# Low-part subtractions on GpSimd: pieces of 256 columns against one instruction per tile, in a fused attention and FFN layer

## The edit

Each of the four subtractions becomes one instruction over the whole tile: 4 pieces become 1 for `GL`, `XL` and `WOL`, and 2 become 1 for `DL`. The elements, their order among the other GpSimd work, and the semaphores are the same.

```diff
-LO_COLS = 256
             def split_gu(i, raw, slot):
                 pool.wait_ge(S["gu_hi"], i + 1)
-                for k in range(2 * NC * P // LO_COLS):
-                    cols = slice(k * LO_COLS, (k + 1) * LO_COLS)
-                    last = nc.gpsimd.tensor_tensor(GL[:, slot, cols], gu_raw[:, raw, cols], GH[:, slot, cols].bitcast(F32), ALU.subtract)
-                last.then_inc(S["gu_lo"], 1)
+                nc.gpsimd.tensor_tensor(GL[:, slot, :], gu_raw[:, raw, :], GH[:, slot, :].bitcast(F32), ALU.subtract).then_inc(S["gu_lo"], 1)
             def split_wd(i, slot):
                 pool.wait_ge(S["wd_hi"], i + 1)
                 at = bass.ds(i, 1)
-                for k in range(C // LO_COLS):
-                    cols = slice(k * LO_COLS, (k + 1) * LO_COLS)
-                    last = nc.gpsimd.tensor_tensor(DL[:, at, cols].rearrange("p o n -> p (o n)"), wd_raw[:, slot, cols],
-                                                   DH[:, at, cols].rearrange("p o n -> p (o n)").bitcast(F32), ALU.subtract)
-                last.then_inc(S["wd_lo"], 1)
+                nc.gpsimd.tensor_tensor(DL[:, at, :].rearrange("p o n -> p (o n)"), wd_raw[:, slot, :],
+                                        DH[:, at, :].rearrange("p o n -> p (o n)").bitcast(F32), ALU.subtract).then_inc(S["wd_lo"], 1)
             def x_lo(n):
                 pool.wait_ge(S["xh"], n)
-                for c in range(NC):
-                    last = nc.gpsimd.tensor_tensor(XL[n % 2][:, c, :], XR[n % 2][:, c, :], XH[n % 2][:, c, :].bitcast(F32), ALU.subtract)
-                last.then_inc(S["xl"], 1)
+                nc.gpsimd.tensor_tensor(XL[n % 2][:, :, :], XR[n % 2][:, :, :], XH[n % 2][:, :, :].bitcast(F32), ALU.subtract).then_inc(S["xl"], 1)
             def wo_lo(u):
                 w, c, n = UNITS[u]
                 pool.wait_ge(S["w_hi"], u + 1)
-                for k in range(n * C // LO_COLS):
-                    at, cols = c + k * LO_COLS // C, slice(k * LO_COLS % C, k * LO_COLS % C + LO_COLS)
-                    last = nc.gpsimd.tensor_tensor(WOL[:, at, cols], w_raw[:, w, at, cols], WOH[:, at, cols].bitcast(F32), ALU.subtract)
-                last.then_inc(S["wo_lo"], 1)
+                nc.gpsimd.tensor_tensor(WOL[:, c:c + n, :], w_raw[:, w, c:c + n, :], WOH[:, c:c + n, :].bitcast(F32), ALU.subtract).then_inc(S["wo_lo"], 1)
```

## The computation

```python
def reference(x, wq, wk, wv, wo, w_gate, w_up, w_down):
    q, k, v = (x @ w.T for w in (wq, wk, wv))        # 32 heads of 16
    q, k = rotary(q), rotary(k)
    p = softmax(causal(q @ k.T * 16 ** -0.5))
    x = layernorm(x + (p @ v) @ wo.T)
    xf = x / 128.0
    inter = silu(xf @ w_gate.T) * (xf @ w_up.T)
    inter_q = trunc(clip(inter * 128, -128, 127))    # to int8
    down = inter_q @ w_down.T
    return layernorm(x + trunc(clip(down * 128, -128, 127)))
```

## Baseline

| Quantity | Value |
|---|---|
| time, median of 3 runs | 368.27 us |
| profiled execution: its own time / its span | 366.66 us / 364.9 us |
| TensorE busy | 344.4 us (94%) |
| DVE busy | 255.0 us (70%) |
| ScalarE busy | 202.4 us (55%) |
| GpSimd busy, instructions | 181.1 us (50%), 266 |
| chain that ended last | PE 76%, DVE 7%, POOL 6% |
| `GL` pieces (L355) | x44, 32.3 us busy, mean 764 ns |
| `DL` pieces (L363) | x22, 19.1 us busy |
| `XL` pieces (L370), `WOL` pieces (L378) | x8, 5.6 us busy; x8, 5.6 us busy |
| 250 to 340 us: TensorE / DVE / GpSimd busy | 89.62 / 50.58 / 27.99 us |

### Profiler output for the unedited kernel

How to read it: one execution, slowest core, us unless ns; L and a number is a source line. 1 busy time by engine, 2 the same in 40 slices (tenths; PEclk the granted TensorE clock), 3 DMA queues, 4 the chain that set the end, 5 groups by cost and what they waited for, 6 DMA issues and landing times.

```text
span 364.9 us, 6834 instructions
## 1 busy us (share of the span) xinstructions
PE 344.4 (94%) x2236; PEld 262.2 (72%) x2236; DVE 255.0 (70%) x896; ACT 202.4 (55%) x323; POOL 181.1 (50%) x266
## 2 busy tenths in 40 slices
PE   8998889999999979979999999999999999999992
PEld 5785556767776647756766688888888888878881
DVE  5847977888699786977556587786455455457876
ACT  5897858959587764875545534654345444321230
POOL 5478656947767574974547312390444433021011
PEclk9999999999999999999999999999999999999998
DMA  7959988493756759769002200232222001001111
GB/s 253 386 113 204 201 127 150 92 208 69 141 75 112 166 92 240 90 132 281 10 7 85 98 1 0 59 99 75 86 86 61 26 29 31 0 0 60 57 57 57
DMA packets 79983, 37.56 MB, mean 103 GB/s; under 512 B 68688, under 2 KB 73168, under 8 KB 79952
## 3 DMA queue, kind: packets, MB, share of 16 engines
q1 hardware_dynamic: 77072, 35.08, 42.0%
q10 hardware_dynamic: 2880, 2.10, 2.7%
HBM read 17.24 MB, written 2.10 MB: 53 GB/s over the span
## 4 chain that ended last, share of the span: by engine, by line
PE 76%; DVE 7%; POOL 6%; ACT 4%; issue 4%; DMA 2%; ACTq 1%; POOLq 0%; DVEq 0%
PE bank L976 8%; PE bank L977 7%; PE bank L978 7%; PE st_pair L977 5%; PE st_pair L978 5%; PE st_pair L976 5%; PE s_pair L976 5%; PE s_pair L978 5%; PE s_pair L977 5%; PE bank L1103 5%; DVE SM L765 3%; PE st_pair L1086 3%; PE bank L1214 3%; PE bank L1215 3%; DMA QT<-MT 2%
## 5 line engine op out<-in xcount | busy, mean ns | idle before, releaser
L765 DVE CUSTOM_DVE_ANT_0 SM<-s_pair,K 128x128 bf16<-128x128 f32 (+1 forms) x172 | 52.3, 351 | 21.1 <-PE s_pair L1071 20.6
L556 ACT ACTIVATE PTS<-st_pair 128x768 f32<-128x768 f32 x64 | 51.8, 809 | 26.1 <-PE st_pair L1087 25.2
L355 POOL TENSOR_TENSOR GL<-gu_raw,GH 128x256 fp32r<-128x256 f32 x44 | 32.3, 764 | 49.6 <-ACT GH L596 49.5
L402 POOL TENSOR_SCALAR_AFFINE_SELECT PTS<-PTS 128x512 f32<-128x512 f32 x64 | 41.0, 647 | 9.2 <-ACT PTS L556 9.1
L687 ACT ACTIVATE f_a<-f_c 128x512 f32<-128x512 f32 x22 | 13.9, 633 | 53.7 <-DVE f_c L901 53.7
L765 DVE CUSTOM_DVE_ANT_0 SM<-bank,K 128x128 bf16<-128x128 f32 x84 | 26.4, 351 | 10.7 <-PE bank L1071 10.6
L1086 PE MATMUL st_pair<-QT 113*128 113x256 bf16 x128 | 28.3, 274 | 4.5 <-ACT PTS L556 4.4
L384 POOL TENSOR_TENSOR RQ<-RQ,QS 128x256 f32<-128x256 f32 x32 | 22.9, 716 | 19.2 <-ACT QS L530 18.6
L363 POOL TENSOR_TENSOR DL<-wd_raw,DH 128x256 fp32r<-128x256 f32 (+1 forms) x22 | 19.1, 890 | 24.5 <-ACT DH L600 24.5
L976 PE MATMUL st_pair<-YH,GH 128*128 128x512 f32 x80 | 31.2, 390 | 0.0
L977 PE MATMUL st_pair<-YL,GH 128*128 128x512 f32 x80 | 31.1, 389 | 0.0
(11 more groups left out here) (154 smaller groups left out, 942.4 us busy)
## 6 DMA issues: line engine op xcount, KB each, us to landing
gu_raw<-wgu SPq DMA_DIRECT2D x11, 512.0 KB, 3.8
w_raw<-wqkvo SPq DMA_DIRECT2D x6, 512.0 KB, 8.9
wd_raw<-wd SPq DMA_DIRECT2D x11, 256.0 KB, 2.9
RES<-x SPq DMA_DIRECT2D x4, 512.0 KB, 5.6
out<-o SPq DMA_DIRECT2D x7, 256.0 KB, 2.0
XR<-xT SPq DMA_DIRECT2D x3, 512.0 KB, 5.1
w_raw<-wqkvo ACTq DMA_DIRECT2D x4, 256.0 KB, 4.6
QT<-QS SPq DMA_TRANSPOSE x64, 3.3
```

The lines of the kernel that those rows point to most:

```text
L355: last = nc.gpsimd.tensor_tensor(GL[:, slot, cols], gu_raw[:, raw, cols], GH[:, slot, cols].bitcast(F32), ALU.subtract)
L402: nc.gpsimd.affine_select(own, own, [[0, 4], [1, P]], ALU.is_ge, zero, base=0, channel_multiplier=-1).then_inc(S["cut"], 1)
L556: nc.scalar.activation(PTS[:, r:r + 2, 0:SW], st_pair[:, :, 0:SW], ACT.Sigmoid, scale=-1.0).then_inc(S["pr"], 1)
L765: last = nc.vector.tensor_tensor_reduce(out=SM[:, (2 * p + half) % 3, cols], in0=bS[(2 * p + half) % 3][:, cols], in1=above, scale=1.0, sc ...
```

## Measured

New time over old: 1.0095, so slower.

| Quantity | Before | After |
|---|---|---|
| time, median | 367.84 us (14 runs, 366.66 to 369.16) | 370.76 us (14 runs, 369.81 to 373.31) |
| ratio of the times, 95% interval | | 1.0095 (1.0077 to 1.0113) |
| span of the profiled execution | 364.9 us | 368.7 us |
| GpSimd busy, instructions | 181.1 us, 266 | 170.9 us, 210 |
| DVE busy | 255.0 us | 258.3 us |

The kernel became about 1% slower, although GpSimd has 10.2 us less to do. The page of the kernel after begins with the span and the busy time of each engine; of its forty slices, two rows show PE's busy share and the granted clock in tenths.

A forecast was written before the change was run, and what follows sets the result against it. TensorE was taken to set the time in the FFN loop, where the change acts most. From 368.27 us, 0.4 us off the chain and 0.2 us of longer DVE holds gave 368.1; forecast 368.0 us, range 366.2 to 370.3.

The forecast's parts named there:

- TensorE sets the time in the FFN loop, and GpSimd's savings there are hidden: FFN loop, where the change acts most: TensorE busy 89.62 of 90 us, GpSimd only 27.99.
- 56 fixed parts of 94 ns, 5.3 us of GpSimd's time: 56 removed GpSimd instructions each save a fixed 94 ns, estimated from two memsets: 5.3 us of 181.1, nearly all beside TensorE.
- At most 0.4 us leaves the chain: Chain that ended last: one four-piece GL block loses 0.28 us, one DL pair 0.09 us; at most 0.4 us gained.
- A DVE tensor_scalar waits for the GpSimd instruction that runs, and would wait for the whole of a longer one: Beside GpSimd: tensor_scalar takes 0.43 us alone, 0.88 inside the DL pair; whole instructions last 1.66 (DL), up to 2.9 (GL).
- In the attention loop six long instructions (four for the gate and up weights, two for x) could catch DVE, 0.2 us in all: Attention loop: four whole GL and two whole XL could hold a tensor_scalar, adding 0.2 us to the path in all.
- Only a tensor_scalar was looked at: FFN and attention loops: the longer hold was estimated from DVE tensor_scalar durations, 0.43 us alone and 0.88 inside DL.
- The strongest way to the other side: DVE's lateness reaches TensorE, 374 us: Attention loop: six holds of most of 2.8 us each delay TensorE 1 us or so; 0.06 for slower by over 1%.

## Looking back

### Why the prediction was wrong

The prediction was 368.0 us, no change, with a range of 366.2 to 370.3 us. Measured were 370.76 us against 367.84 us before, a ratio of 1.0095 (1.0077 to 1.0113). The time lies 0.5 us above the range, and the kernel became slower, clear of the noise, where no change was forecast.

**The main cause.** Two GpSimd instructions, the subtractions for the output weights' low part, ran back to back from 33.0 to 37.75 us, 2.37 us each in place of eight of about 0.7 us. Two small DVE instructions of 16 columns, which write `MP`, the pieces of the score maxima, and take 0.17 us each while GpSimd is idle, met them and took 1.00 and 2.29 us. DVE resumed 2.6 us late, TensorE waited 2.74 us for the maxima of the scores, and in that wait its granted clock fell to 0.50 (1.2 GHz) until about 45 us. The first exponential started 3.96 us late and the last FFN block 3.86 us late. With these two tiles alone whole the kernel took 371.45 us (ratio 1.0089); with these two alone in pieces and all others whole it took 367.14 us (ratio 0.9994, against 367.93 us before). With every tile whole and TensorE kept busy through this wait and the next, so that its clock stayed full, it took 369.65 us (ratio 1.0069, 1.0041 to 1.0097) and the first exponential lagged by 2.5 us. So the hold is the larger part of the loss in the trace, 2.5 us, and the clock the rest: 1.4 us at the first exponential, of which about 1 us is left at the end of the FFN. The ratios alone do not separate the clock's part from noise.

**Point by point.**

- *TensorE sets the time in the FFN loop, and GpSimd's savings there are hidden.* Right. TensorE is busy 50.00 of 50 us from 250 to 300 us in both kernels, and the lag of DVE's products behind the kernel before stays at 3.86 us from 252 to 317 us.
- *56 fixed parts of 94 ns, 5.3 us of GpSimd's time.* The mechanism was right, the size off by half. GpSimd fell by 10.2 us, which is 0.18 us for each of the 56; by tile it is 0.13 to 0.16 us for `XL`, `WOL` and `GL` and 0.25 us for `DL`. The memsets, from which the 94 ns came, have no input; the subtraction itself was the row to ask, and only a run could give its two lengths. The time of the kernel did not hang on it.
- *At most 0.4 us leaves the chain.* A little low: the `GL` step on the chain went from 2.78 to 2.36 us, and the `DL` step from 1.83 to 1.69 us, 0.56 us together. TensorE's wait behind the `DL` pair fell from 0.4 to 0.2 us. With `GL`, `XL` and `DL` whole and the output weights in pieces the ratio was 0.9994 (0.9963 to 1.0024): such a gain is too small to be seen.
- *A DVE tensor_scalar waits for the GpSimd instruction that runs, and would wait for the whole of a longer one.* Right, but it fell on another instruction than was said. In the FFN loop the first instruction of the clip (`f_c`) started 0.07 us ahead of the `DL` pair before and took 0.43 us; after the change `DL` came earlier, caught it in every second block, and it took 1.21 us. ScalarE, which waited for it, started later by the difference; TensorE stayed busy.
- *In the attention loop six long instructions (four for the gate and up weights, two for x) could catch DVE, 0.2 us in all.* This is the step that failed. The list left out the two `WOL` instructions, although the same text counts their six removed pieces, and it weighed only the tiles with the most pieces. The two run back to back at the head of the loop, where TensorE already waited 0.21 and 1.29 us for DVE's maxima in the kernel before, so that a late maximum stops it at once. With the six on the list whole and these two in pieces nothing measurable was lost; the two that were missing account for the loss: 2.5 us more of hold on the path where 0.2 us had been allowed.
- *Only a tensor_scalar was looked at.* This narrowed the same step further. The costlier hold, 2.1 of the 2.9 us, fell on a scalar_tensor_tensor with both inputs in SBUF. It was held 0.4 us already in the kernel before, where it took 0.58 us in the midst of pieces of 256 columns, and that row could have been read ahead of the change.
- *The strongest way to the other side: DVE's lateness reaches TensorE, 374 us.* The mechanism was named, with 0.06 for slower by over 1%; it happened once, at a place not named, and not six times by 1 us, and the ratio of 1.0095 lies at the edge of that 1%. That idle time can cost TensorE its clock as well was not in the sum; in the trace this added about 1 to 1.4 us.

The Trainium skill, page "SBUF — State Buffer", section "Who interferes with whom", states that DVE contends with GpSimd when it runs in a 2-port mode or has two SBUF inputs while GpSimd reads SBUF, and that the later of the two "fully blocks" for the whole instruction. This case's traces agree: the tensor_scalar was held 0.8 us and the scalar_tensor_tensor 2.1 us, each to the end of the GpSimd instruction then running, and both 1.0 us with pieces of 512 columns. That the tensor_scalar ran in a 2-port mode is not shown by any row. The same section says that an instruction with at most one SBUF input outside those modes does not contend; here too the trace agrees, as the rotation (`RQ`, one input in PSUM, one in SBUF) kept its 0.47 us at 35.07 us beside a piece of `WOL` in the kernel before, and the subtraction for `YL` its 0.69 us at 162.64 us in the kernel after, in the midst of a `GL` that ran from 162.53 to 164.89 us.

### What to carry to other kernels

The DVE instructions held here ended with the GpSimd instruction that ran beside them, so its length set how long they could be held (the small `MP` instructions took up to 2.29 us beside whole tiles of 2.36 us, 1.20 us beside pieces of 512 columns of 1.28 us, and at most 0.82 us in the kernel before), and one long instruction may cost more than the fixed parts of four short ones bring: here 0.9 us saved on GpSimd in `WOL` against 2.5 us more of hold on the path. Before lengthening or merging work on GpSimd, list every instance in time, the few at the head of a stage first, and see what DVE issues while each runs and who waits for it; a small DVE instruction whose duration varies (0.17 us and 0.58 us here, same shape) already shows the hold. If the long form is wanted, move it behind the DVE instruction that matters: with one wait added ahead of the second tile the kernel with every tile whole took 367.50 us, against 367.93 us of the kernel before beside it.

### What the runs showed of the hardware

- Two dependent small DVE instructions can be held by two long GpSimd instructions in a row, 2.9 us in all. The first `MP` instruction was done as the first whole `WOL` tile ended (35.45 against 35.40 us); the second started at 35.48 us and found the second `WOL` tile running. With four pieces of 512 columns it was the same, 1.0 us and 1.0 us. A turn between two GpSimd instructions is not certain: in the kernel before, an `MP` instruction that started at 109.90 us, 0.04 us ahead of a GpSimd instruction, ended only with it (0.82 us), and one that started at 34.36 us, as far ahead, took 0.17 us. What decides this is left open.
- The granted clock of TensorE fell to 0.50 in a wait of 2.74 us in the kernel after. With six idle products in that wait it fell at about the end of the next one, of 1.30 us. With the output weights in pieces of 512 columns it stayed at 1.00 past a wait of 1.92 us and fell in the next, of 1.30 us. In the kernel before, the wait of 1.29 us at the same place passed with the clock at 1.00 in the profiled execution. Why one execution keeps its clock over that wait and another does not is left open. Among 17 runs of the kernel before, from 365.85 to 369.66 us, a lower mean clock (0.987 to 0.997) tends to go with a longer time, though not in every run: 366.82 us had 0.989 and 368.13 us had 0.996.
- Whole tiles were cheaper on GpSimd than the memsets suggested: eight pieces of 256 columns of `WOL` took 5.57 us from the first start to the last end and two whole tiles 4.71 us, so 0.14 us per removed instruction where the memsets gave 0.094 us.
